# Loads one behind every second wide group, sums kept by block and gate, and a GRU candidate moved ahead

## The edit

The store in memory gets the layout block, gate, step, column, so a pair of groups is one run of 4 KB in a partition's row, and a step's row comes back in four runs of 512 B. ScalarE's queue takes the first weight piece; the other inputs and weights are asked for singly, each behind a named group or step. The head has 18 groups. 48 products of the identity matrix run before the first group. In the steps that follow one with a late group, the GRU's candidate comes ahead of the LSTM's first two gates on TensorE, ScalarE and VectorE.

```diff
--- before.py
+++ after.py
@@ -64,7 +64,9 @@
 
 FRONT = 50
 WIDE_BANKS = (4, 5, 6)
-HEAD_GROUPS = 13
+HEAD_GROUPS = 18
+
+CLOCK_WARM = 48
 LATE_STEPS = tuple(range(17, 31))
 STAGES = 2
 
@@ -76,10 +78,12 @@
 def h_weights(k): return 1 + k
 def x_weights(k): return SCALES + k
 
-SPREAD_AFTER = {0: 7, 1: 8, 2: 9, 3: 10, 4: 11}
-H_HIGH_AFTER = {9: 0, 10: 1, 11: 2, 12: 3}
-
-GRU_LOADS_AFTER = 6
+SPREAD_AFTER = {0: 8, 1: 10, 2: 12, 3: 14, 4: 16}
+H_HIGH_AFTER = {11: 0, 13: 1, 15: 2, 17: 3}
+
+X_AFTER = {0: 2, 2: 3, 4: 4}
+WEIGHTS_AFTER = {6: 4, 8: 5, 10: 6, 12: 7, 14: LSTM_PIECES + 6, 16: LSTM_PIECES}
+WEIGHTS_IN = {0: LSTM_PIECES + 1, 1: LSTM_PIECES + 2, 2: LSTM_PIECES + 3}
 
 H_LOW_STEPS = {0: 2, 1: 3, 2: 0, 3: 1}
 MAX_STEPS = {0: 6, 1: 0, 2: 1, 3: 2, 4: 3, 5: 4, 6: 5}
@@ -287,6 +291,10 @@
 
             return gru_at(i - 1)
 
+        def candidate_first(i):
+
+            return i - 1 > GRU_LATE and len(groups_at(i - 1)) > 0
+
         def propagated_at(i):
 
             return [g for g in candidate_at(i) if gru_prop(g)]
@@ -422,20 +430,19 @@
         @block.sync
         def _(sp):
             load_x(sp, 0)
-            load(sp, 0)
             sp.dma_start(h0_raw[:], h0).then_inc(loaded_small, 16)
             sp.dma_start(bias_raw[:], biases).then_inc(loaded_small, 16)
             for k in range(1, 4):
                 load(sp, k)
-            by_step = kept_store.rearrange("p (t k c) -> p t k c", k=4, c=COLS)
+            load_x(sp, 1)
+            by_block = kept_store.rearrange("p (b k t c) -> p b k t c", b=WIDE_BLOCKS, k=4, c=COLS)
 
             def store_group(q):
                 s, k, half = GROUPS[q]
                 if half == 0:
                     return
-                first = s * WIDE
                 sp.wait_ge(wide_taken, q + 1)
-                sp.dma_start(by_step[:, first:first + WIDE, k, :],
+                sp.dma_start(by_block[:, s, k, :, :],
                              staged[:, stage(q)].rearrange("p t n s -> p t (n s)")).then_inc(stored[stage(q)], 16)
 
             def bring_back(i):
@@ -447,8 +454,8 @@
                     if i >= KEPT_RING:
                         sp.wait_ge(gate_sum, 4 * (i - KEPT_RING + 1) + part_of_rows)
                     rows = slice(part_of_rows * P // BACK_PARTS, (part_of_rows + 1) * P // BACK_PARTS)
-                    sp.dma_start(kept_at(i)[rows].rearrange("p g n s -> p (g n s)"),
-                                 kept_store[rows, n * KEPT:(n + 1) * KEPT]).then_inc(x_back[i % KEPT_RING], 16)
+                    sp.dma_start(kept_at(i)[rows].rearrange("p g n s -> p g (n s)"),
+                                 by_block[rows, n // WIDE, :, n % WIDE, :]).then_inc(x_back[i % KEPT_RING], 16)
 
             for q in range(8):
                 store_group(q)
@@ -614,7 +621,9 @@
                 pe.wait_ge(p_bias, p_biased(g))
                 fast_product(gru_bank(P_), gru_h(P_), g_parts, True, True, gru_rough(g)).then_inc(p_mm, 1)
 
-            pe.wait_ge(identity_made, 1)
+            pe.wait_ge(identity_made, 2)
+            for _ in range(CLOCK_WARM):
+                mm(ps[:, MAX_BANK, 0:P], identity[:], identity[:], start=True, stop=True)
             for q in range(HEAD_GROUPS):
                 lstm_wide(q)
                 for n, behind in SPREAD_AFTER.items():
@@ -628,9 +637,12 @@
                 for q in groups_at(i):
                     lstm_wide(q)
             for i in range(GRU_LATE, STEPS + 1):
+                first, second = (candidate_at(i), []) if candidate_first(i) else ([], candidate_at(i))
+                for g in first:
+                    gru_c(g)
                 for _ in lstm_at(i):
                     lstm_h_products(i, (0, 1))
-                for g in candidate_at(i):
+                for g in second:
                     gru_c(g)
                 for _ in lstm_at(i):
                     lstm_h_products(i, (2, 3))
@@ -774,18 +786,14 @@
 
 
 
-            act.wait_ge(loaded[lstm_x(LSTM_ORDER[0])], 16)
-            for c in range(1, len(X_PARTS)):
-                load_x(act, c)
-            for k in range(4):
-                load(act, 4 + k)
+            load(act, 0)
             act.wait_ge(loaded_small, 32)
             for q in range(HEAD_GROUPS):
                 wide_take(q)
-                if q == GRU_LOADS_AFTER:
-                    load(act, LSTM_PIECES + 6)
-                    for j in range(4):
-                        load(act, LSTM_PIECES + j)
+                if q in X_AFTER:
+                    load_x(act, X_AFTER[q])
+                if q in WEIGHTS_AFTER:
+                    load(act, WEIGHTS_AFTER[q])
                 if q in H_HIGH_AFTER:
                     h_high_part(H_HIGH_AFTER[q])
 
@@ -824,6 +832,8 @@
                 for k in range(4):
                     lstm_gate(i, k)
                 lstm_cell(i)
+                if i in WEIGHTS_IN:
+                    load(act, WEIGHTS_IN[i])
                 if i in HIGH_STEPS:
                     gru_high(HIGH_STEPS[i])
                 for q in groups_at(i):
@@ -831,10 +841,13 @@
                 for s in blocks_at(i):
                     scale_block(s)
             for i in range(GRU_LATE, STEPS + 1):
+                first, second = (candidate_at(i), []) if candidate_first(i) else ([], candidate_at(i))
+                for g in first:
+                    gru_gate(C_, g, c_sum, cand_tanh, g + 1, back[:, 4:5])
                 for _ in lstm_at(i):
                     lstm_gate(i, 0)
                     lstm_gate(i, 1)
-                for g in candidate_at(i):
+                for g in second:
                     gru_gate(C_, g, c_sum, cand_tanh, g + 1, back[:, 4:5])
                 for _ in lstm_at(i):
                     lstm_gate(i, 2)
@@ -1354,13 +1367,17 @@
                 lstm_state(i)
                 weights_at(i)
             for i in range(GRU_LATE, STEPS + 1):
+                first, second = (candidate_at(i), []) if candidate_first(i) else ([], candidate_at(i))
+                for g in first:
+                    gru_zc(g)
+                    gru_sum(C_, c_mm, c_sum, g + 1, gru_rough(g))
                 for _ in lstm_at(i):
                     lstm_sum(i, 0)
                     lstm_sum(i, 1)
                 for g in propagated_at(i):
                     if p_biased(g) == g // CHUNK + 1:
                         propagation_bias(i)
-                for g in candidate_at(i):
+                for g in second:
                     gru_zc(g)
                     gru_sum(C_, c_mm, c_sum, g + 1, gru_rough(g))
                 for _ in lstm_at(i):
```

## The computation

```python
# layer 0: LSTM, x = x + lstm(x)
xW = einsum('ntd,dg->ntg', x, Wx) + b
a = xW[t] + h @ Wh                       # gates i, f, o, g
c = sigmoid(a_f) * c + sigmoid(a_i) * tanh(a_g)
h = sigmoid(a_o) * tanh(c)
# layer 1: GRU, x = x + gru(x)
z = sigmoid([x_t, h] @ Wz + bz)
r = sigmoid([x_t, h] @ Wr + br)
h_cand = tanh([x_t, r * h] @ Wh + bh)
h_new = (1 - z) * h + z * h_cand         # output of the step
h_next = tanh(h_new @ Wp + bp) if (t + 1) % 4 == 0 and t < T - 1 else h_new
```

## The kernel as it stood

| | |
|---|---|
| time, median of 3 runs | 1109.09 us (1107.75 to 1113.82) |
| the profiled execution's own time | 1114.6 us |
| its span, slowest core (of 1094.4 to 1112.9) | 1112.9 us |
| TensorE busy (matmul / weight load) | 1054.5 us (95%) / 1011.9 us |
| VectorE, ScalarE, GpSimd busy | 781.7, 492.2, 214.2 us |
| TensorE's first product starts | 9.76 us |
| share of the chain that ended last: TensorE / DMA | 89% / 5% |
| DMA, 0 to 45 us | 245 to 325 GB/s |
| mean granted TensorE clock, 30 to 90 us / 90 to 200 us | 0.81 to 0.85 / 1.00 |

### Profiler output for the unedited kernel

How to read it: one execution, slowest core, us unless ns; L and a number is a source line. 1 busy time by engine, 2 the same in 40 slices (tenths; PEclk the granted TensorE clock), 3 DMA queues, 4 the chain that set the end, 5 groups by cost and what they waited for, 6 DMA issues and landing times.

```text
span 1112.9 us, 64097 instructions; the slowest of 8 cores (1094.4 to 1112.9 us)
## 1 busy us (share of the span) xinstructions
PE 1054.5 (95%) x28951; PEld 1011.9 (91%) x28951; DVE 781.7 (70%) x2236; ACT 492.2 (44%) x1362; POOL 214.2 (19%) x473
## 2 busy tenths in 40 slices
PE   6669999999999999999999999999999999999994
PEld 5558888888998999999999999999999999999994
DVE  2348545546565777777878887888888787887874
ACT  1135355534555544444444444444444444444441
POOL 0000000001111111122222332222233222232221
PEclk9889999999999999999999999999999999999998
DMA  9986443332121111111111111111111111111100
GB/s 285 277 223 142 123 94 87 89 87 71 49 69 44 51 33 30 32 27 43 42 33 40 39 32 40 43 37 36 40 39 32 41 42 31 40 38 42 30 14 15
DMA packets 59002, 72.40 MB, mean 65 GB/s; under 512 B 8032, under 2 KB 40800, under 8 KB 56416
## 3 DMA queue, kind: packets, MB, share of 16 engines
q1 hardware_dynamic: 56848, 55.10, 19.0%
q10 hardware_dynamic: 1872, 13.11, 3.8%
HBM read 47.20 MB, written 20.97 MB: 61 GB/s over the span
## 4 chain that ended last, share of the span: by engine, by line
PE 89%; DMA 5%; DVE 2%; issue 1%; ACT 1%; DVEq 0%; SPq 0%; ACTq 0%
PE ps L542 71%; PE ps L562 18%; DMA kept_store<-shared 4%; DMA arena<-in_weights 1%; DVE g_both L1172 1%; ACT shared L759 0%; ACT g_both L773 0%; DVE pre L1190 0%; DVE fresh L1277 0%; DVE shared L1284 0%; DVE pre L1172 0%; DVE zc L1270 0%; DVE u L1199 0%; ACT xs L770 0%; DVE g_parts L1283 0%
## 5 line engine op out<-in xcount | busy, mean ns | idle before, releaser
L542 PE MATMUL ps<-h_parts,arena 128*128 128x64 f16 (+1 forms) x11712 | 369.8, 191 | 2.2 <-issue 0.7
L542 PEld LDWEIGHTS ps<-h_parts,arena 128*128 128x128 f16 x11712 | 352.5, 98 | 8.5 <-issue 3.6
L562 PE MATMUL ps<-xs,arena 128*128 128x256 f32 x1024 | 238.9, 393 | 29.1 <-ACT shared L759 19.4
L562 PEld LDWEIGHTS ps<-xs,arena 128*128 128x128 f32 x1024 | 198.3, 197 | 57.2 <-issue 29.6
L542 PE MATMUL ps<-x_parts,arena 128*128 128x64 f16 (+1 forms) x7776 | 245.2, 192 | 3.5 <-issue 3.0
L542 PEld LDWEIGHTS ps<-x_parts,arena 128*128 128x128 f16 x7776 | 233.1, 98 | 5.7 <-issue 4.8
L1172 DVE TENSOR_REDUCE pre<-ps 128x128 f32<-128x384 f32 x320 | 174.6, 553 | 40.0 <-PE ps L542 39.0
L1172 DVE TENSOR_REDUCE g_both<-ps 128x128 f32<-128x384 f32 (+1 forms) x286 | 152.1, 532 | 52.4 <-PE ps L542 49.7
L773 ACT ACTIVATE g_both<-g_both,back_half 128x128 f32<-128x128 f32 x176 | 70.7, 402 | 219.8 <-DVE g_both L1172 218.9
L773 ACT ACTIVATE gates<-pre,back_half 128x128 f32<-128x128 f32 x240 | 95.3, 397 | 140.3 <-DVE pre L1172 140.3
L542 PE MATMUL ps<-g_parts,arena 128*128 128x64 f16 (+1 forms) x4560 | 148.9, 192 | 7.4 <-DVE shared L1284 3.1
(11 more groups left out here) (111 smaller groups left out, 859.1 us busy)
## 6 DMA issues: line engine op xcount, KB each, us to landing
shared<-kept_store SPq DMA_DIRECT2D x416, 64.0 KB, 2.2
kept_store<-shared SPq DMA_DIRECT2D x32, 512.0 KB, 4.4
arena<-in_weights ACTq DMA_DIRECT2D x9, 1024.0 KB, 20.1
arena<-in_weights SPq DMA_DIRECT2D x6, 1024.0 KB, 10.3
out<-shared SPq DMA_DIRECT2D x16, 256.0 KB, 2.2
xs<-in_x ACTq DMA_DIRECT2D x3, 1024.0 KB, 15.7
xs<-in_x SPq DMA_DIRECT2D x1, 512.0 KB, 5.0
xs<-in_x ACTq DMA_DIRECT2D x1, 512.0 KB, 20.5
```

Source lines behind the costliest of these rows:

```text
L542: ins = mm(slots(b)[:, 1:1 + parts, m, :], part(piece, w)[:, n * D + m * P:n * D + (m + 1) * P], state[:, n, 0:parts, :], start=first and ...
L562: ins = mm(ps[:, wide_bank(q), at * WIDE_COLS:(at + 1) * WIDE_COLS], arena[:, lstm_x(LSTM_ORDER[k]), n * D + m * P:n * D + (m + 1) * P], x ...
```

## On the chip

Run time went down by 1.5%.

The kernel after takes 1092.94 us (median of 8 runs, 1091.38 to 1096.17) against 1109.48 us (8 runs, 1107.75 to 1113.82) for the kernel before: ratio 0.9848, 95% interval 0.9829 to 0.9867, so faster by 16.5 us. The prediction was 1088 us (1079 to 1099). The time is that of the slowest core; the profiled execution after is one of 1093.7 us.

The account below looks back on a forecast made before the run. The prediction took the kernel as bound by TensorE, busy for 95% of the span, with the change acting in the head. Waits -19.4, clock -6, new costs +7 and candidate first -3 sum to -21.4, so 1088 us, range 1079 to 1099.

Parts of the forecast that it names:

- The waits in the head: In the head, TensorE's two waits for ScalarE's eviction, held up by slowly landing stores, would both go: -19.4 us.
- The stores to long rows alone would help too, by the same wait: In the head, storing to long rows without the rest would also shorten the wait for the store; no size given.
- The clock: In the head, most of the time lost to groups slowed by the lowered clock after waits would go: -6 us.
- New costs in the early steps: Two steps with one group covering the next state, lower clock, ScalarE's casts in step 0, 512 B pieces: +7 us.
- Candidate first: Behind late groups, it should remove some waits for the GRU state, such as 1.05 us at 248.59, and slow group: -3.
- The rival, maxima and scales too late, 1116 us: Late pieces delay VectorE's maxima, scales and step 0; scattered bringing back delays early steps: 1116 us; chance of slower 0.04.

## Afterwards

### Why the prediction was right, and where a step was off

**The waits in the head, -19.4 us forecast: right, and the main cause.** Before, the store of a pair of groups took 26.4 and 23.2 us to land, the first beside what was left of some 13 MB of inputs asked for by 14.4 us, the second beside 5 MB more asked for from 47.3 us on; ScalarE could not evict and TensorE stood for 19.4 us (18.8 in the median core). After, TensorE doesn't wait for an eviction on any core. What brought it is the pacing of the loads: with the loads paced and the old layout the kernel took 1093.5 us (ratio 0.983 to the kernel before), with the new layout and the loads at once 1102.9 us (0.991), with neither, the rest of the change kept, 1110.8 us (1.0015), and with both, the change itself, 1092.9 us (0.985). So the pacing is enough without the layout, and the layout adds nothing beside it that the time shows. All four have 18 groups in the head, where the kernel before has 13; whether paced loads would do with 13 was not run.

**"The stores to long rows alone would help too, by the same wait": half right.** Alone they brought some six tenths of the gain, (1.0015 - 0.9908) / (1.0015 - 0.9848) = 0.64 by the ratios; their intervals leave 0.4 to 0.9. They free the first store: SyncE's queue moves 4.0 KB instead of 0.9 KB in a packet, and 1.90 MB instead of 1.14 MB in 25 us beside the loads. A second wait, 7.2 to 10.0 us, stays, behind 15 groups and not 11: there the store isn't issued until twelve transfers that bring sums back have been, and these wait for a store that takes some 11 us to land.

**The clock, -6 us forecast: right, measured some -5.5.** From the first group to the first LSTM product the median core spent 78.9 us before: 19.0 in waits for evictions and scales, 0.4 in a wait for the state, and 59.9 in work, where 15 groups at 3.47 us are 52.1; so 7.8 us went in slow groups. After, it spent 69.8 us: no wait but 1.5 for the state, and 68.2 in work, where 19 groups are 65.9; so 2.3 us. A pair behind a wait took 9.45 us (with the loads at once) and takes 6.96 in the unbroken head. What stayed is the slow start: nine groups take 33.0 us, where 9 x 3.48 (half of a pair's 6.96) is 31.3. The 48 products ahead of it end 2.6 to 5.4 us before the first weights are there, and on core 0, with 5.4 us idle, the granted clock of the first groups was 0.50 in 9 to 14 us, the lower of the two levels, 1.2 GHz.

**New costs in the early steps, +7 us forecast: a mis-sized term; measured 2.8.** The prediction took 4.8 us from the end of a step's products to the next state. That number came from a step in which VectorE was busy with a weight maximum when the products ended at 90.61; the timeline of the kernel before, core 4, shows it:

```profile
90.44 2.28 DVE L1060 TENSOR_REDUCE piece_max<-arena 128x1 f32<-128x2048 f32 x1
```

The sums of the step could start only behind it, at 92.64. In the kernel after, the step with a single group to cover it has no such work (timeline, core 0):

```profile
142.65 1.75 PE L549 MATMUL ps<-h_parts,arena 128*128 128x32 f16 x64
...
144.26 3.70 PE L569 MATMUL ps<-xs,arena 128*128 128x256 f32 x16
...
146.68 0.29 DVE L1237 TENSOR_TENSOR h_parts<-o_scaled,tanh_c 128x128 f16<-128x128 f32 x1 [0.19 <-ACT tanh_c L785]
```

The state is written by 146.97, 2.6 us behind the products (142.65 + 1.75 = 144.40), and one group of 3.5 us covers it with no wait. Only the first step waits, 1.5 us (0.4 in the median core before), as ScalarE's cast of 1.89 us stands ahead of its gates; and on five of the eight cores the pair behind it runs slow (8.56 to 8.84 us against 7.15). From the first LSTM product to the first GRU product, which has four groups fewer after, the median core lost 140.8 - (153.0 - 4 x 3.47) = 1.7 us; with the 1.1 us by which the wait grew, 2.8. Bringing back in pieces of 512 B held up nothing that these waits show.

**Candidate first, -3 us forecast: wrong in sign; measured +1.4.** This is the step that failed, and in two ways. The prediction expected it to remove waits of TensorE for the GRU state, and named one of 1.05 us at 248.59 in the kernel before. That wait is in the first step that has a candidate, where the condition `i - 1 > GRU_LATE` leaves the order as it was. It is there after too, with the slow group behind it (timeline, core 0):

```profile
228.40 0.97 PE L549 MATMUL ps<-g_parts,arena 128*128 128x32 f16 x32 [1.05 <-DVE shared L1297]
229.22 5.39 PE L569 MATMUL ps<-xs,arena 128*128 128x256 f32 x16
```

Where the order did change, the state was to come earlier, as its candidate's product does. But on VectorE the state stands behind the LSTM's u and third sum, and the change moved the products that these need to later; TensorE waits 0.17 us in steps that had no wait before. With the candidate put back behind, the stretch from the first GRU product to the last wide group takes 126.4 us instead of 127.8. With the candidate first and VectorE's state moved ahead too, it takes 126.7: the waits of 0.17 us are gone, but nothing is gained on the old order.

**The sum.** Forecast were -18.4 us up to the GRU's start (waits -19.4, clock -6, new costs +7) and -3 behind it; the median core measured -20.7 and +1.4. To within 0.1 us, the -20.7 are -19.0 of waits, -5.5 of slow groups, +2.8 of new costs and +0.9 for a first group that starts later, a term that the forecast did not have. So two misses, 2.3 us too little and 4.4 us too much, partly cancel: the median core's span went from 1107.4 to 1086.9, by 20.5 us (medians of single stretches don't add up exactly). The measured time fell by 16.5, 4.9 less than the 21.4 forecast, so that the forecast was as near as it was is in part luck. In the profiled execution of before, the stretch behind the last wide group takes 710.8 to 725.0 us on the eight cores, and in that of after 714.6 to 725.7, with the same work; the time takes the slowest core, and on the other chips the kernel before took 1111.7 and 1108.5 us. The profiled execution of before was also a long one (1114.6 us, where the median is 1109.5). The difference of 4 us between the two accounts is within that scatter and was not taken apart further.

**The rival, maxima and scales too late, 1116 us: not so.** In the kernel after one core waits 1.4 us for a scale, and the others show no such wait.

### What to carry to other kernels

When an engine waits for a small store beside large loads, first ask which of the loads are needed yet: asking for each one behind the work that precedes its use freed both stores here, and the store's layout then made no difference that the time showed. Before an order is changed to remove a wait, check that the change reaches the step that has the wait. Before an engine's order is changed to make a value earlier, look at which engine writes that value and what stands ahead of it there. A latency read from one step holds only for steps in which the same work stands ahead of it: read it from a step without side work, and add that work where it stands.
